# First tap of the convolution taken on VectorE from the raw copy instead of on ScalarE from the bank, with new orders of work

## The chip, the cores and the metric

One core of a Trainium2 chip runs the whole program. The metric is the device time of one execution in microseconds (us). The engines are TensorE (PE, with its weight loads as PEld), VectorE (DVE), ScalarE (ACT), GpSimd (POOL) and SyncE (SP), which here issues every DMA. Each runs its own instructions in order and waits on semaphores for the others.

## What is computed

One layer: a layernorm with modulation, a gated delta-rule attention over chunks, a second layernorm and a small mixture of experts. The change touches the attention's front, which is a depthwise causal convolution of four taps over time, followed by silu:

```python
xc = jnp.swapaxes(qkv, 1, 2)
yc = jax.lax.conv_general_dilated(xc, conv_w[:, None, :], (1,), [(K - 1, 0)], feature_group_count=conv_dim)
qkv = jax.nn.silu(jnp.swapaxes(yc, 1, 2))
...
M = jnp.where(stril, jnp.einsum('bhncd,bhnmd->bhncm', k_beta, k) * decay, 0.0)
T = jax.scipy.linalg.solve_triangular(eye + M, jnp.broadcast_to(eye, M.shape), lower=True)
...
v_new = v_i - jnp.einsum('bhcd,bhde->bhce', kcd_i, state)
state = state * jnp.exp(g_last)[..., None, None] + jnp.einsum('bhcd,bhce->bhde', k_i * ..., v_new)
```

There are 2 sequences of 1024 tokens, 16 key heads with 2 value heads each, and a head has 128 channels. Everything is float32 but for parts of the triangular inverse.

## The kernel before, in words

The program has three parts. The first (layernorm, gates) and the last (second layernorm, experts) are not touched. The middle is 32 "halves", one for each key head and sequence. A half has two stages, and the kernel overlaps stage B of one half with stage A of the next. A first half has stage A only, then a loop with two halves in its body runs 15 times, then one more full half, and a last one with stage B only.

The work of a half is cut into steps, and each engine has its own list of them in the table `ORDER`; the engine goes through its list strictly in that order. Nothing else sets the order. The steps that the text speaks of, by their names in the lists:

- **Stage A.** `P.k`, `P.q`, `P.v0`, `P.v1`: TensorE projects a tile of 128 channels x 1024 tokens in two PSUM banks (L682), and ScalarE reads each bank twice: once scaled by the last tap into the tile itself (L862) and once as it is into `raw`, three columns in (L863). There are two banks, `pp0` and `pp1`, which all such steps use in turn, so a step can fill its bank only when the step two before it has had its bank read. `conv.k` to `conv.v1`: VectorE adds the three other taps from shifted views of `raw`, one instruction of 128x1024 each (L1015), and ScalarE then does silu in place (L868). `R` and `K` transpose k to tokens and back round the norm (`norm_k`: L1023, L1026, POOL L1217, L1028). `decay` is the matrix of decays (DVE L1042, ACT L885, POOL L1223). `S.q` is the square sum of q. `KK.0` to `KK.3` multiply k and q with k and apply decays and gates (PE L722, DVE L1054 and L1058, ACT L914, POOL L1236). Four DMAs then store the result, one gathers its diagonal blocks (`NB`), and step `D` on VectorE inverts these (L1068 to L1118). ScalarE transposes, and SyncE writes the inverses and places them with sixteen small DMAs (L617). `X.l.g` and `M.l.g` (levels l = 1 to 3, groups g = 0, 1) build the full inverse from them: PE L741, DVE L1127, ACT L926, POOL L1260, PE L763 and L766, ACT L937 or L943, DVE L1137.
- **Stage B.** For each chunk c of 128 tokens, `Ba.c` (PE L779, L780; DVE R L1145; ACT L954), `Bb.c` (PE L790; ACT L963), `Bc.c` (PE L799, L801; DVE S L1154 and o L1165; ACT L970; POOL L1282 to L1288) and `Be.c` (DVE L1174). A chunk's `Ba` needs the state S of the chunk before, so this is a chain through four engines. `Z` (PE L811), `O` (PE L819, ACT L985) and `Y` (PE L828, DVE L1183) are the gate, the transposed output and the last product.

Two of the waits that the change touches, as the kernel before has them (a step of the convolution counts 3 on the semaphore `s_conv`, 12 for a half):

```python
act.wait_ge(s_conv, h.A(12, 3 * i + 3))      # silu of tile i, on ScalarE
pool.wait_ge(s_conv, h.A(12, 12))            # step I, which reuses raw, on GpSimd
```

Of the kernel before, what the change touches and what calls it, by code (L numbers as in the profile page):

```python
# [27 lines left out]
ALU = mybir.AluOpType  # L28
ACT = mybir.ActivationFunctionType
AX_X = mybir.AxisListType.X  # L30

P = 128
BATCH, SEQ, DM = 2, 1024, 256
# [10 lines left out]
TAPS = 4  # L44
# [14 lines left out]
BLK = 512  # L59
# [3 lines left out]
TILE_COL = {"q": 0, "k": 1, "v0": 2, "v1": 3}  # L63
# [4 lines left out]

ORDER = {
# [5 lines left out]
    "act":  # L75
# [4 lines left out]
    "dve":  # L80
# [3 lines left out]
    "pool":  # L84
        "norm_k decay Bc.0 Bc.1 Bc.2 zero.0 KK.0 I.0 KK.1 I.1 Bc.3 KK.2 zero.1 Bc.4 KK.3 X.1.0 Bc.5 X.1.1 X.2.0 "
        "Bc.6 X.2.1 Bc.7 X.3.0 cols X.3.1",
}


# [74 lines left out]
def build(nc, d_x, d_wqkv, d_wz, d_wo, d_conv, d_wba, d_dt, d_alog, d_norm, d_c, d_wmod,  # L164
# [5 lines left out]
    with ExitStack() as keep:  # L170
# [324 lines left out]
        with ExitStack() as c2:  # L495
# [341 lines left out]
            def _(act):  # L837
# [5 lines left out]
                def step(h, s):  # L843
                    kind, a, b = s[0], h.pa, h.pb
                    if kind == "P":
                        i = TILES.index(s[1])
                        if i >= 2 or h.later:
                            act.wait_ge(s_conv, h.A(12, 3 * i - 3))
                        if i == 0:
                            act.wait_ge(ld_w[a], h.loads_a(48))  # L850
                            if h.later:
# [1 line left out]
                                act.wait_ge(half_done["pe"], h.before())  # L853
                        if i == 2 and h.later:
                            act.wait_ge(s_ttf, h.A(2, 0))
                        t = {"k": qk[a][:, 1, :], "q": qk[a][:, 0, :], "v0": vT[:, 0, :], "v1": vT[:, 1, :]}[s[1]]
                        w = cw[a][:, TILE_COL[s[1]], TAPS - 1:TAPS]
                        for hf in range(2):
                            ps, done = content(h, (*s, hf))
                            at = TAPS - 1 + hf * BLK  # L860

                            nc.scalar.activation(t[:, hf * BLK:(hf + 1) * BLK], ps[:], ACT.Copy, scale=w)  # L862
                            nc.scalar.activation(raw[i % 2][:, at:at + BLK], ps[:], ACT.Copy).then_inc(done, 1)  # L863
                    elif kind == "conv":
                        i = TILES.index(s[1])
                        act.wait_ge(s_conv, h.A(12, 3 * i + 3))
                        t = {"k": qk[a][:, 1, :], "q": qk[a][:, 0, :], "v0": vT[:, 0, :], "v1": vT[:, 1, :]}[s[1]]
                        nc.scalar.activation(t, t, ACT.Silu).then_inc(s_silu2, 1)  # L868
                        if i == 1:
# [123 lines left out]
            def _(dve):  # L993
# [9 lines left out]
                def step(h, s):  # L1003
                    kind, a, b = s[0], h.pa, h.pb
                    if kind == "conv":
# [2 lines left out]
                            written(h, ("P", s[1], hf))  # L1008
                        t = {"k": qk[a][:, 1, :], "q": qk[a][:, 0, :], "v0": vT[:, 0, :], "v1": vT[:, 1, :]}[s[1]]
                        w = cw[a][:, TILE_COL[s[1]], :]  # L1010
                        for j in range(1, TAPS):
                            if j > 1:
                                dve.wait_ge(s_conv, h.A(12, 3 * i + j - 1))
                            k = TAPS - 1 - j
                            v.scalar_tensor_tensor(t, raw[i % 2][:, k:k + SEQ], w[:, k:k + 1], t, ALU.mult,  # L1015
                                                   ALU.add).then_inc(s_conv, 1)
# [193 lines left out]
            def _(pool):  # L1210
                g_ = nc.gpsimd

                def step(h, s):
# [35 lines left out]
                        g_.memset(t, 0.0).then_inc(s_zero, 1)  # L1249
                    elif kind == "I":  # L1250
                        g = s[1]
                        pool.wait_ge(s_conv, h.A(12, 12))
                        waited_alone(pool)
                        g_.tensor_copy(XF[g], ipat[:, 0, :].unsqueeze(1).to_broadcast([P, GU, 64])).then_inc(s_xi, 1)
                    elif kind == "X":
                        _, l, g = s
                        x = (l - 1) * NG + g
                        size = SIZES[l - 1]
                        pool.wait_ge(s_xh, h.A(NX, x + 1))
                        g_.tensor_tensor(blocks(XI[l - 1], size, 0, 1, 0),  # L1260
                                         XF[g].rearrange("p u (q e) -> p u q e", e=size),
                                         blocks(XI[l - 1], size, 0, 0, 0), ALU.subtract).then_inc(s_xl, 1)
                        if l < LV:
                            pool.wait_ge(s_xl, h.A(NX, x + 1))
                            waited_alone(pool)
                            g_.tensor_copy(XF[g], ipat[:, l, :].unsqueeze(1).to_broadcast([P, GU, 64])
                                           ).then_inc(s_xi, 1)
                        if l == LV:
                            us = slice(g * GU, (g + 1) * GU)
                            pool.wait_ge(s_tlo, h.A(NLO, NLO - 2 + 2 * g))  # L1270
                            if h.later:
                                pool.wait_ge(half_done["pe"], h.before())
                            g_.tensor_tensor(TT[a][:, us, 0:64], TT16[:, 0, us, 0:64], TT16[:, 1, us, 0:64],
                                             ALU.add).then_inc(s_ttf, 1)
                    elif kind == "Bc":
                        c = s[1]
                        pool.wait_ge(s_osq, h.B(8, c + 1))
                        if c >= 2:
                            pool.wait_ge(s_on, h.B(8, c - 1))
                        f = ff[c % 2]  # L1280
                        waited_alone(pool)
                        g_.tensor_scalar(f[:, 0], oss[c % 2][:], rq2[b][:, c:c + 1], float(HD * EPS_RMS),  # L1282
                                         ALU.mult, ALU.add).then_inc(s_f, 1)
                        pool.wait_ge(s_f, h.B(24, 3 * c + 1))
                        g_.tensor_tensor(f[:, 1], f[:, 0], neghalf[:, 0:RATIO], ALU.pow).then_inc(s_f, 1)
                        pool.wait_ge(s_f, h.B(24, 3 * c + 2))
                        waited_alone(pool)
                        g_.tensor_scalar(f[:, 2], f[:, 1], rq[b][:, c:c + 1], float(np.sqrt(HD)), ALU.mult,  # L1288
                                         ALU.mult).then_inc(s_f, 1)
# [258 lines left out]
```

## Time and profile before

| | us |
|---|---|
| three runs | 3745.39, 3756.58, 3760.86; median 3756.58 |
| the profiled execution | 3775.28, with a span of 3773.7 |
| busy on PE / DVE / ACT / POOL | 2961.1 (78%) / 2309.3 (61%) / 2042.7 (54%) / 1297.5 (34%) |
| chunk 7 of the first and of the last half | 276.1 and 3359.4, 31 halves apart |

The shares are means over the span. The halves fill it from about 101 us to about 3362 us; before and after them stand the untouched parts. So what the change is worth has to be read inside one half. The text takes the half from 994.8 us to 1096.5 us and looks at the next one beside it, since the two halves of a loop body don't take the same time. In the timelines a row is: start in us, its length in us, engine, line, operation, output<-inputs, shape, number of instructions merged, and in brackets how long the engine stood idle before it and what ended that. Rows of different engines overlap.

### The profile page before, as it was taken

The page shows a single profiled execution, that of the slowest core. Times are in us where ns is not written, and L with a number is a line of the kernel's source. Part 1 is how long each engine was busy: PE and PEld are TensorE (multiplying, and loading weights), DVE is VectorE, ACT ScalarE, POOL GpSimd, SP SyncE. Part 2 cuts the span into 40 slices and gives each one's busy share as a digit, 9 for nine tenths or more (in the row PEclk, how much of TensorE's full clock was granted, in tenths as well). Part 3 has the DMA queues.
Part 4 walks back from the last instruction along what each step waited for, and adds up shares of the span by engine and source line. Part 5 has one row for each costly group of instructions (what it writes and reads, how often), then busy time and mean ns, then how long its engine had stood idle before and what let it go on. Part 6 is the DMA issues. An engine that isn't in the chain of part 4 may idle for free. (4 is left out here: it accounts for less than half of the span.)

```text
span 3773.7 us, 67905 instructions
## 1 busy us (share of the span) xinstructions
PE 2961.1 (78%) x22030; PEld 2047.7 (54%) x22030; DVE 2309.3 (61%) x5043; ACT 2042.7 (54%) x4785; POOL 1297.5 (34%) x1606
## 2 busy tenths in 40 slices
PE   5578777878777878777787878787787777757999
PEld 4355555555555555555555556555555555544433
DVE  3566666766666666667666766676756676623222
ACT  1466566666566656566665666566656566630110
POOL 0244343334443444444343433344434444410000
PEclk7699898999899999999988998899989899987999
DMA  1211111111111111111111111111111111120000
GB/s 51 60 42 42 42 42 30 40 40 42 41 36 37 42 43 42 42 30 42 42 42 31 41 38 42 42 42 35 40 39 42 43 42 36 19 84 0 6 6 11
DMA packets 461875, 142.28 MB, mean 38 GB/s; under 512 B 360089, under 2 KB 443289, under 8 KB 456628
## 3 DMA queue, kind: packets, MB, share of 16 engines
q1 hardware_dynamic: 461492, 137.43, 15.1%
q8 instruction: 209, 3.42, 0.4%
q14 instruction: 174, 1.43, 0.2%
HBM read 92.54 MB, written 44.83 MB: 36 GB/s over the span
## 5 line engine op out<-in xcount | busy, mean ns | idle before, releaser
L682 PE MATMUL pp<-hT,wq 128*128 128x512 f32 x1024 | 508.9, 637 | 60.8 <-ACT zs L977 43.1
L779 PE MATMUL bk<-S,qk 128*128 128x256 f32 x512 | 195.2, 467 | 231.7 <-DVE S L1154 171.8
L682 PEld LDWEIGHTS pp<-hT,wq 128*128 128x128 f32 x1024 | 205.6, 210 | 288.6 <-issue 188.0
L1217 POOL TENSOR_TENSOR rk<-ssk,expo 128x8 f32<-128x8 f32 x32 | 53.3, 1666 | 880.9 <-DVE ssk L1026 880.9
L1145 DVE SCALAR_TENSOR_TENSOR R<-bk,neg,vs 128x128 f32<-128x128 f32 x512 | 155.6, 345 | 325.8 <-PE bk L780 325.8
L1260 POOL TENSOR_TENSOR XI<-raw,XI 128x512 f16<-128x512 f32 x192 | 222.1, 1157 | 331.9 <-ACT XI L926 330.2
L1282 POOL TENSOR_SCALAR ff<-oss,rq 128x2 f32<-128x2 f32 x256 | 99.3, 388 | 625.3 <-ACT t L970 610.3
L790 PE MATMUL bk<-R,TT 128*128 128x128 f32 x1024 | 181.7, 303 | 165.5 <-ACT t L954 163.3
L1015 DVE SCALAR_TENSOR_TENSOR vT<-raw,cw,vT 128x1024 f32<-128x1024 f32 x192 | 291.8, 1520 | 9.3 <-ACT raw L863 4.8
L811 PE MATMUL pp<-wz,hT 128*128 128x256 f32 x1024 | 278.8, 421 | 10.8 <-ACT vs L905 10.8
L954 ACT ACTIVATE t<-bk,eg 128x128 f32<-128x128 f32 x512 | 159.4, 363 | 230.4 <-DVE R L1145 230.4
L790 PEld LDWEIGHTS bk<-R,TT 128*128 128x128 f32 x1024 | 146.3, 202 | 245.4 <-ACT t L954 93.7
L1015 DVE SCALAR_TENSOR_TENSOR qk<-raw,cw,qk 128x1024 f32<-128x1024 f32 x192 | 246.3, 1283 | 48.4 <-ACT raw L863 43.8
L828 PE MATMUL pp<-onT,wo 128*128 128x512 f32 x512 | 259.2, 642 | 0.9 <-ACT onT L985 0.9
L1154 DVE SCALAR_TENSOR_TENSOR S<-S,egl,bo 128x128 f32<-128x128 f32 x448 | 134.3, 341 | 192.6 <-PE bo L801 192.6
L779 PEld LDWEIGHTS bk<-S,qk 128*128 128x128 f32 x512 | 86.9, 209 | 277.7 <-DVE S L1154 202.6
L722 PE MATMUL pp<-qk 128*128 128x256 f32 x512 | 162.4, 457 | 95.2 <-DVE gb L1058 54.8
L811 PEld LDWEIGHTS pp<-wz,hT 128*128 128x128 f32 x1024 | 206.1, 212 | 46.4 <-ACT vs L905 18.2
L970 ACT ACTIVATE t<-o 128x128 f32<-128x128 f32 x512 | 153.6, 307 | 125.9 <-DVE o L1165 125.9
L1174 DVE SCALAR_TENSOR_TENSOR on<-o,ff,zs 128x128 f32<-128x128 f32 x512 | 208.2, 457 | 13.0 <-DVE gb L1058 7.6
L766 PE MATMUL tb<-vT,XI 128*128 128x64 f16 x4608 | 204.3, 200 | 2.5 <-ACT TT L943 1.4
L963 ACT ACTIVATE yl<-bk,slc 128x128 f32<-128x128 f32 x512 | 159.6, 366 | 85.2 <-PE bk L790 85.2
(213 smaller groups left out, 7162.6 us busy)
## 6 DMA issues: line engine op xcount, KB each, us to landing
gb<-gate_rows SPq DMA_DIRECT2D x32, 1024.0 KB, 5.0
n_rows<-gb SPq DMA_DIRECT2D x128, 256.0 KB, 2.3
wq<-in_wqkv SPq DMA_DIRECT2D x32, 512.0 KB, 3.3
wz<-in_wz SPq DMA_DIRECT2D x32, 256.0 KB, 3.3
wo<-in_wo SPq DMA_DIRECT2D x32, 256.0 KB, 4.1
block_inverses<-WH SPq DMA_DIRECT2D x64, 128.0 KB, 1.8
NB<-n_rows SPq DMA_DIRECT2D x32, 128.0 KB, 3.1
Tw<-block_inverses SPq DMA_DIRECT2D x256, 16.0 KB, 2.8
```

What stands on the lines that cost most here:

```text
L682: last = mm(ps[:], wq[a][:, kt, co:co + HD], hT[:, kt, at:at + BLK], start=(kt == 0), stop=(kt == KT - 1))
L722: last = mm(ps[:, j * 256:(j + 1) * 256], qk[a][:, 1, c * CH:(c + 1) * CH], qk[a][:, :, c * CH:(c + 1) * CH], start=True, stop=True)
L766: last = mm(tb[:, cols], xi[:, z, u, :], blocks(TT16, size, g, t, 1)[:, u], **flags)
L779: mm(bk[:, 0:256], qk[b][:, 1, c * CH:(c + 1) * CH], S[:], start=True, stop=True)
L790: last = mm(bk[:, r * HD:(r + 1) * HD], TT[b][:, 2 * c + r, :], R[:, r * HD:(r + 1) * HD], start=True, stop=True)
L811: last = mm(ps[:, j * 256:(j + 1) * 256], hT[:, kt, at:at + CH], wz[b][:, kt, :], start=(kt == 0), stop=(kt == KT - 1))
L828: last = mm(ps[:], wo[b][:, r, nt * P:(nt + 1) * P], onT[:, r, :], start=(r == 0), stop=(r == RATIO - 1))
L954: last = nc.scalar.activation(t1[c % 2][:, r * HD:(r + 1) * HD], bk[:, 256 + r * HD:256 + (r + 1) * HD], ACT.Copy, scale=eg[b][:, 2 * c + ...
L963: last = nc.scalar.activation(t[:, r * HD:(r + 1) * HD], bk[:, r * HD:(r + 1) * HD], ACT.Copy, scale=k[:, 2 * c + r:2 * c + r + 1])
L1015: v.scalar_tensor_tensor(t, raw[i % 2][:, k:k + SEQ], w[:, k:k + 1], t, ALU.mult, ALU.add).then_inc(s_conv, 1)
L1174: last = v.scalar_tensor_tensor(on[(c // 2) % 2][:, c % 2, r * HD:(r + 1) * HD], o[c % 2][:, r * HD:(r + 1) * HD], ff[c % 2][:, 2, r:r + 1 ...
L1260: g_.tensor_tensor(blocks(XI[l - 1], size, 0, 1, 0), XF[g].rearrange("p u (q e) -> p u q e", e=size), blocks(XI[l - 1], size, 0, 0, 0), AL ...
```

## The change

ScalarE no longer writes the scaled tile in step `P`; it only copies the bank to `raw`. VectorE gets a fourth instruction in step `conv`, ahead of its three: a tensor_scalar of 128x1024 that multiplies `raw` by the last tap into the tile. The counts on `s_conv` go from 3 to 4 for a tile, and the waits that protect the tile from being overwritten early move from ScalarE to VectorE. All four lists of `ORDER` are replaced.

```diff
-        "Ba.0 P.k Bb.0 P.q Bc.0 Ba.1 R.0 R.1 Bb.1 Z.0 P.v0 Bc.1 S.q K.0 Ba.2 K.1 KK.0 KK.1 Bb.2 KK.2 KK.3 Bc.2 P.v1 "
+        "Ba.0 P.k Bb.0 P.q Bc.0 Ba.1 R.0 R.1 Bb.1 Z.0 Bc.1 P.v0 Ba.2 S.q K.0 K.1 Bb.2 Z.1 Bc.2 KK.0 Ba.3 KK.1 KK.2 "
...
-                            act.wait_ge(s_conv, h.A(12, 3 * i - 3))
+                            act.wait_ge(s_conv, h.A(16, 4 * i - 4))
...
-                        t = {"k": qk[a][:, 1, :], "q": qk[a][:, 0, :], "v0": vT[:, 0, :], "v1": vT[:, 1, :]}[s[1]]
-                        w = cw[a][:, TILE_COL[s[1]], TAPS - 1:TAPS]
                         for hf in range(2):
                             ps, done = content(h, (*s, hf))
                             at = TAPS - 1 + hf * BLK
-
-                            nc.scalar.activation(t[:, hf * BLK:(hf + 1) * BLK], ps[:], ACT.Copy, scale=w)
                             nc.scalar.activation(raw[i % 2][:, at:at + BLK], ps[:], ACT.Copy).then_inc(done, 1)
...
-                        act.wait_ge(s_conv, h.A(12, 3 * i + 3))
+                        act.wait_ge(s_conv, h.A(16, 4 * i + 4))
...
+                        if i == 0:
+                            dve.wait_ge(ld_w[a], h.loads_a(48))
+                            if h.later:
+                                dve.wait_ge(half_done["pe"], h.before())
+                        if i == 2 and h.later:
+                            dve.wait_ge(s_ttf, h.A(2, 0))
+                        v.tensor_scalar(t, raw[i % 2][:, TAPS - 1:TAPS - 1 + SEQ], w[:, TAPS - 1:TAPS], None,
+                                        ALU.mult).then_inc(s_conv, 1)
                         for j in range(1, TAPS):
-                            if j > 1:
-                                dve.wait_ge(s_conv, h.A(12, 3 * i + j - 1))
+                            dve.wait_ge(s_conv, h.A(16, 4 * i + j))
...
-                        pool.wait_ge(s_conv, h.A(12, 12))
+                        pool.wait_ge(s_conv, h.A(16, 16))
```

What the lists do is seen in the instructions. First VectorE in the loop body, from the end of `conv.q` to the first `KK`, before the change (L1154 and L1165 are `Bc`, L1145 is `Ba`):

```order
L1015 SCALAR_TENSOR_TENSOR qk<-raw,cw,qk 128x1024
...
L1023 TENSOR_REDUCE ssk<-N 128x8
...
L1028 TENSOR_TENSOR ktok<-ktok,rk 128x1024
L1154 SCALAR_TENSOR_TENSOR S<-S,egl,bo 128x128 x2
...
L1165 TENSOR_TENSOR o<-t,bo 128x256
...
L1015 SCALAR_TENSOR_TENSOR vT<-raw,cw,vT 128x1024
...
L1145 SCALAR_TENSOR_TENSOR R<-bk,neg,vs 128x128 x2
...
L1054 TENSOR_TENSOR att<-pp,gb 128x512
```

and the same place after it (three lines are added above, so the lines are 3 higher; L1013 is the new instruction):

```order
L1018 SCALAR_TENSOR_TENSOR qk<-raw,cw,qk 128x1024
...
L1177 SCALAR_TENSOR_TENSOR on<-o,ff,zs 128x128 x2
L1157 SCALAR_TENSOR_TENSOR S<-S,egl,bo 128x128 x2
...
L1026 TENSOR_REDUCE ssk<-N 128x8
...
L1031 TENSOR_TENSOR ktok<-ktok,rk 128x1024
L1148 SCALAR_TENSOR_TENSOR R<-bk,neg,vs 128x128 x2
...
L1013 TENSOR_SCALAR vT<-raw,cw 128x1024
...
L1018 SCALAR_TENSOR_TENSOR vT<-raw,cw,vT 128x1024
...
L1157 SCALAR_TENSOR_TENSOR S<-S,egl,bo 128x128 x2
...
L1057 TENSOR_TENSOR att<-pp,gb 128x512
```

`Bc.1` and `Be.0` now stand between `conv.q` and `norm_k`, and `Bc.2` ahead of `KK.0`; `Ba.3` comes between `KK.0` and `KK.1`.

Second, TensorE where the first product of the full inverse (`X.1`, L741) starts, before:

```order
L779 MATMUL bk<-S,qk 128x256
L780 MATMUL bk<-S,qk 128x256
...
L741 MATMUL tx<-Tw,N 128x64 x48
L790 MATMUL bk<-R,TT 128x128 x2
L819 MATMUL pp<-identity,on 128x128 x4
...
L763 MATMUL ta<-XI,vT 128x64 x16
```

and after:

```order
L819 MATMUL pp<-identity,on 128x128 x4
L779 MATMUL bk<-S,qk 128x256
L780 MATMUL bk<-S,qk 128x256
L790 MATMUL bk<-R,TT 128x128 x2
...
L741 MATMUL tx<-Tw,N 128x64 x24
L799 MATMUL bo<-yl,ktok 128x256
L801 MATMUL bo<-y,att 128x128 x2
L741 MATMUL tx<-Tw,N 128x64 x24
```

`O.1` (L819) and `Bb.6` (L790) now stand ahead of `X.1.0`, and `Bc.6` between the two groups.

Third, TensorE at the end of the half, before:

```order
L819 MATMUL pp<-identity,on 128x128 x8
...
L741 MATMUL tx<-Tw,N 128x64 x16
...
L766 MATMUL tb<-vT,XI 128x64 x24
...
L828 MATMUL pp<-onT,wo 128x512 x4
...
L766 MATMUL tb<-vT,XI 128x64 x24
```

and after:

```order
L828 MATMUL pp<-onT,wo 128x512 x2
...
L741 MATMUL tx<-Tw,N 128x64 x16
...
L766 MATMUL tb<-vT,XI 128x64 x24
L828 MATMUL pp<-onT,wo 128x512 x2
...
L766 MATMUL tb<-vT,XI 128x64 x24
```

One of the two last `Y` (L828) has moved ahead of `X.3.1`, and `O.2` and `O.3` ahead of `X.3.0`.

## Rows read from the trace of the kernel before

**Rows 1.** Page, busy time; then one line's instructions: VectorE's memset of S.
```profile
PE 2961.1 (78%) x22030; PEld 2047.7 (54%) x22030; DVE 2309.3 (61%) x5043; ACT 2042.7 (54%) x4785; POOL 1297.5 (34%) x1606
...
L1160 DVE MEMSET S<- x32: 272/272/272, 276.1 to 3359.4; 128x256 f32 x32
```

**Rows 2.** Busy time by stretch: PE, PEld, DVE, ACT, POOL, clock, DMA, GB/s.
```profile
994.80:1036.00 41.20, 33.05 (x124) 21.67 (x125) 29.60 (x64) 29.39 (x58) 8.20 (x9) 0.88 0.12 34
1036.00:1067.80 31.80, 23.80 (x98) 17.92 (x96) 19.44 (x50) 16.40 (x48) 14.77 (x17) 0.84 0.27 38
1067.80:1096.50 28.70, 25.71 (x435) 19.94 (x433) 17.48 (x35) 15.74 (x41) 17.52 (x24) 0.94 0.08 30
...
1134.70:1163.60 28.90, 20.70 (x97) 15.65 (x96) 19.43 (x50) 16.38 (x48) 14.82 (x17) 0.94 0.22 30
```

**Rows 3.** Single lines: count, ns min/median/max, first and last start.
```profile
L862 ACT ACTIVATE qk<-pp,cw x128: 687/687/688, 105.2 to 3209.3; 128x512 f32<-128x512 f32 x128
...
L1015 DVE SCALAR_TENSOR_TENSOR vT<-raw,cw,vT x192: 1274/1285/2003, 125.1 to 3246.8; 128x1024 f32<-128x1024 f32 x192
...
L248 DVE TENSOR_SCALAR hT<-xc,mod x8: 807/808/812, 48.9 to 3413.3; 128x1024 f32<-128x1024 f32 x8
...
L1116 DVE TENSOR_SCALAR WH<-W x32: 295/994/1000, 157.8 to 3257.6; 128x256 f16<-128x256 f32 x32
```

**Rows 4.** Timeline of VectorE, from conv.k to the solve D.
```profile
1003.87 3.93 DVE L1015 SCALAR_TENSOR_TENSOR qk<-raw,cw,qk 128x1024 f32<-128x1024 f32 x3 [3.02 <-ACT raw L863]
...
1016.19 1.22 DVE L1023 TENSOR_REDUCE ssk<-N 128x8 f32<-128x1024 f32 x1 [2.21 <-ACT N L873]
...
1021.39 5.34 DVE L1015 SCALAR_TENSOR_TENSOR vT<-raw,cw,vT 128x1024 f32<-128x1024 f32 x3
...
1034.73 1.12 DVE L1058 SCALAR_TENSOR_TENSOR gb<-pp,nsc,gb 128x128 f32<-128x128 f32 x4
1036.10 1.14 DVE L1174 SCALAR_TENSOR_TENSOR on<-o,ff,zs 128x128 f32<-128x128 f32 x4 [0.25 <-DVE gb L1058]
...
1039.69 0.61 DVE L1145 SCALAR_TENSOR_TENSOR R<-bk,neg,vs 128x128 f32<-128x128 f32 x2 [1.61 <-PE bk L780]
1040.22 3.92 DVE L1015 SCALAR_TENSOR_TENSOR vT<-raw,cw,vT 128x1024 f32<-128x1024 f32 x3
1044.37 0.61 DVE L1154 SCALAR_TENSOR_TENSOR S<-S,egl,bo 128x128 f32<-128x128 f32 x2 [0.24 <-PE bo L801]
...
1046.20 0.61 DVE L1145 SCALAR_TENSOR_TENSOR R<-bk,neg,vs 128x128 f32<-128x128 f32 x2 [0.90 <-PE bk L780]
1046.73 0.28 DVE L1068 TENSOR_SCALAR NB<-NB 128x256 f32<-128x256 f32 x1
```

**Rows 5.** Timeline of GpSimd, decay in the same half.
```profile
1022.43 3.22 POOL L1223 TENSOR_SCALAR_AFFINE_SELECT gb<-gb 128x1024 f32<-128x1024 f32 x2 [3.07 <-ACT gb L885]
```

**Rows 6.** Timeline of SyncE's queue.
```profile
1038.22 0.36 SPq L604 DMA_DIRECT2D NB<-n_rows  x1
...
1057.17 4.03 SPq L617 DMA_DIRECT2D Tw<-block_inverses  x8
```

**Rows 7.** DMA issues: KB each, median us to landing.
```profile
NB<-n_rows SPq DMA_DIRECT2D x32, 128.0 KB, 3.1
Tw<-block_inverses SPq DMA_DIRECT2D x256, 16.0 KB, 2.8
```

**Rows 8.** Timeline of TensorE, end of the half.
```profile
1060.89 3.62 PE L811 MATMUL pp<-wz,hT 128*128 128x256 f32 x8
...
1067.80 1.56 PE L741 MATMUL tx<-Tw,N 128*128 128x64 f16 x48
1069.32 0.71 PE L790 MATMUL bk<-R,TT 128*128 128x128 f32 x4
1069.90 0.66 PE L819 MATMUL pp<-identity,on 128*128 128x128 f32 x4
...
1088.65 0.63 PE L819 MATMUL pp<-identity,on 128*128 128x128 f32 x4 [2.61 <-DVE on L1174]
```

More of the change, by code:

```diff
@@ L70 @@
     "pe":
[3 rows of a table removed]
[3 rows of a table added]
         "M.3.1",
     "act":
[4 rows of a table removed]
[4 rows of a table added]
     "dve":
[3 rows of a table removed]
[3 rows of a table added]
     "pool":
-        "norm_k decay Bc.0 Bc.1 Bc.2 zero.0 KK.0 I.0 KK.1 I.1 Bc.3 KK.2 zero.1 Bc.4 KK.3 X.1.0 Bc.5 X.1.1 X.2.0 "
-        "Bc.6 X.2.1 Bc.7 X.3.0 cols X.3.1",
+        "Bc.0 norm_k decay Bc.1 KK.0 Bc.2 zero.0 I.0 cols KK.1 KK.2 Bc.3 zero.1 Bc.4 I.1 KK.3 X.1.0 Bc.5 Bc.6 X.1.1 "
+        "X.2.0 Bc.7 X.2.1 X.3.0 X.3.1",
 }
```

18 rows, old and new, of the table ORDER are left out of this document.

## The prediction

> **What bounds the kernel now.** I read the page's busy times first: PE is at 78% and no engine is full, so no engine's total sets the time [rows 1]. VectorE's memset of S runs once in each half with a stage B; first and last start are 3083.3 us and 31 halves apart, so a half takes 99.46 us [rows 1]. What I look for is who waits inside one half. The table by stretches cuts the half in three, at the start of the block solve's data being ready and at the first inverse product: 41.2 us, 31.8 us and 28.7 us [rows 2]. In the first, DVE and ACT are busy 29.6 and 29.4 us and PE 33.05; in the third PE is busy 25.71 of 28.70 us. So the first stretch is a chain through DVE, ACT and PE, and the third is nearly TensorE's own length. The second is the chain KK, DMA, solve, DMA, with stage B beside it. Then I read the timelines along that chain: conv.k starts when `raw` is there, after 3.02 us of idle time; conv.v0 lies between norm_k and KK; KK.3 ends at 1035.85; the solve starts at 1046.73 [rows 4].
>
> **What goes.** ScalarE's scaled reads: 256 instructions (8 in a half, 32 halves; the row for q and k shows half of them) at 687 ns make 176 us of ACT, 5.5 us in each half [rows 3]. ACT is not what ends the time, so of this only what stands in front of a waited-for result counts. In conv.k the last scaled read stands ahead of the last copy to `raw`, so `raw` is ready 0.69 us sooner. For conv.q VectorE is still in conv.k, and for conv.v0 still in norm_k, so there it gives nothing. The rest of the 5.5 us is slack on ACT.
>
> **What comes.** 128 tensor_scalar of 128x1024 on VectorE. The trace of before has none at this place. The nearest row is the layernorm's last step, the same shape from SBUF to SBUF with float32 scalars: 808 ns [rows 3]. I take 0.81 us: 3.2 us in a half, 104 us in all. From below it is bound by 0.7 us (a somewhat simpler operation than that row's two); from above by the three-operand form of the same shape at 1.29 us, or 2.0 us, the longest of that form, which it reached beside GpSimd's work [rows 3].
>
> That neighbour matters. The three taps of conv.v0 take 5.34 us where conv.v1's take 3.92, and GpSimd's decay runs from 1022.43 to 1025.65 beside the former [rows 4, 5]. A small tensor_scalar of 256 columns (L1116) takes 994 ns where one of the same columns (L1068) takes 0.28 us: 0.71 us of being held up [rows 3, 4]. I price this at nothing in the forecast, since the new instruction starts ahead of the taps that already suffer, and give it a case of its own below.
> The Trainium skill, page "SBUF — State Buffer", section "SBUF: two separate sides", says that VectorE and GpSimd share one pair of ports under an exclusive lock, which a VectorE operation in a two-port mode takes for its whole length, the later one being fully blocked. By that rule the new instruction both can be held and can hold GpSimd, which speaks against the change. The trace's 994 ns agrees with the first; a holding of GpSimd no row here isolates.
>
> **First stretch, to KK.3.** On DVE's chain: conv.k +0.81 -0.69 = +0.12; conv.q +0.81; conv.v0 +0.81. Moved in ahead of KK.3: Bc.2 (0.93 us, as chunk 3's, from 1044.37 until the idle time of 0.90 ahead of 1046.20) and Ba.3 (0.53, from 1039.69 to 1040.22) [rows 4]. Moved out: Bc.1, 0.93, which now fills the 2.21 us in which DVE waits for the squares ahead of norm_k [rows 4]. Sum +2.3 us: KK.3 ends near 1038.1.
>
> **To the solve.** Before, Be.0, Be.1 (1.14), Bc.2, a wait of 1.61, Ba.3, conv.v1 (3.92), Bc.3, a wait of 0.90 and Ba.4 lie between KK.3 and the solve: 10.9 us [rows 4]. Now it is Be.1, Be.2 (1.14), Bc.3 (0.93), conv.v1 (3.92 + 0.81 = 4.73) and Ba.4 (0.53): 7.3 us, and the work between is now done ahead. That gives 1045.5; with the same sort of handoffs (0.3 to 1.3 us, above all P.v1's second bank, which waits for KK.3) I take the solve as unmoved at 1046.7. Does its data come in time? NB was issued 2.37 us after KK.3's end and lands 3.1 us later [rows 6, 7]: 5.5 us after KK.3, so at 1043.6. It has 3 us in hand, where before it had 5.4. This is the cover of the first stretch: past it every us on KK.3 costs one.
>
> **To X.1.0.** Before, it starts at 1067.80; its DMAs (eight, issued until 1061.2, landing 2.8 us after issue) are there at 1064.0 [rows 6 to 8]. So it is TensorE's order, and not the DMA, that sets it. Now Bb.6 stands ahead, which has to wait for R and the scaled read of Ba.6: before, it ended about 1069.9. O.1 (0.66 us) fits in the wait for S ahead of Ba.6 [rows 8]. Be.2 no longer lies between solve and Bc.4, which brings stage B forward by 0.57 us (half of 1.14) [rows 4]. X.1.0 starts at 1069.3, which is **1.5 us later**.
>
> **Third stretch.** PE's 25.71 us of work lose Bb.6 (0.58) and O.1 (0.66): 24.5 us. Idle time was 2.99, of which 2.61 is one wait of O.3 for Be.7 [rows 2, 8]; now Be.7 is done before X.2.1, O.2 and O.3 stand after it, and one Y covers the last chain. I leave 1.0 us of waits. So 25.5 us where 28.7 were, **3.2 us less**, and the half ends 1.7 us sooner.
>
> **Sum.** 31 x 1.7 = 53 us less. The first half has no stage B to fill with and no Be to take out: +3.2 - 0.7 = +2.5. Net -50: the profiled execution would go from 3775.3 to 3725. That execution lies 18.7 us above the median of the runs, 3756.6, and against that median the time is **3707 us**.
>
> **The rivals.**
> *The clock helps as well.* The same second stretch takes 31.80 us at a granted clock of 0.84 in one half and 28.90 us at 0.94 in the next [rows 2]; Z.3, eight matmuls of 256 columns, takes 3.62 us at 1.2 GHz [rows 8]. TensorE had waited before it. If stage B further ahead keeps it at 2.4 GHz in both, 15 halves give 2.9 us each: 44 more, 3663. For it: less idle time in stretch three. Against: the gap behind Bc.4, while DVE solves, is as it was.
> *Nothing is left.* The lists were written so that TensorE finds less to do between the X and M steps. If the waits I put at 1.0 us are 2.7, because each level goes through DVE, ACT and GpSimd and has fewer B steps to hide behind, the 1.7 us are gone; or if the good halves fall to the lower clock too (+2.9 in 16 halves, 46 us). Then 3750 to 3760.
> *DVE becomes the bound: slower.* If the new instruction costs as much as a tap (1.29, +0.48 on three of the four: 1.4 us) and is held by GpSimd in two of the four places (2 x 0.71 = 1.4), and KK.3, later by that, uses up the 3 us of cover so that another 0.6 comes through, it is +3.4 - 1.7 = +1.7 us in a half, 53 us: 3809. It decides from about 1.3 us an instruction on. The 808 ns of the like row speaks against it, the 5.34 us beside decay for it.
>
> **Chances.** Forecast 0.44, clock helps 0.18, nothing left 0.22, slower 0.16. The forecast's own range is 3680 to 3735; with the other cases, leaving out half of the slower case and a little of the best, 3655 to 3785. A measurement of this kernel can tell about 0.5% (19 us) from no change. Faster by more: 0.44 + 0.18 and a little of the third, 0.65; within: 0.20; slower: 0.15.
>
> **What would show it.** Right: a tensor_scalar of about 0.81 us four times in a half; ACT's busy time down by about 176 us and DVE's up by about 104; the solve at the same distance from the half's start (51.9 us); X.1.0 about 1.5 us later after the solve's start than 21.1 us; from X.1.0 to the last M about 25.5 us, without O.3's wait of 2.6 us; the memsets of S 97.8 us apart. Wrong: the solve waiting for the NB gather; tensor_scalar rows over 1.3 us; TensorE waiting in several places for GpSimd or ACT between X and M, or at 1.2 GHz in a place where it was not.

## The result, and the profile after

| | before | after |
|---|---|---|
| median of the runs, us | 3758.72 (4 runs) | 3622.17 (3615.73 to 3627.65, 4 runs) |
| ratio | | 0.9637, 95% interval 0.9597 to 0.9677 |
| span of the profiled execution | 3773.7 | 3617.8 |

The change makes the kernel 3.6% faster, 137 us. The prediction had the direction but forecast 3707 us, 50 us less, with a range down to 3655. The page of after, busy time, which answers to [rows 1], then the memset of S and the lines of the convolution, which answer to [rows 1, 3]:

```profile
PE 2923.6 (81%) x22030; PEld 2034.4 (56%) x22030; DVE 2377.9 (66%) x5171; ACT 1902.1 (53%) x4529; POOL 1299.6 (36%) x1606
...
L1163 DVE MEMSET S<- x32: 272/272/272, 269.3 to 3206.2; 128x256 f32 x32
...
L1013 DVE TENSOR_SCALAR qk<-raw,cw x64: 742/746/755, 108.5 to 3061.6; 128x1024 f32<-128x1024 f32 x64
L1013 DVE TENSOR_SCALAR vT<-raw,cw x64: 753/904/1574, 125.5 to 3093.3; 128x1024 f32<-128x1024 f32 x64
...
L1018 DVE SCALAR_TENSOR_TENSOR vT<-raw,cw,vT x192: 1283/1285/1289, 127.1 to 3096.7; 128x1024 f32<-128x1024 f32 x192
```

ACT is busy 141 us less: the removed reads add up to 176, but in before each of them still ran when the next read of the same bank began, and the busy time counts an overlap once. DVE is busy 69 us more, although the new instructions add up to 106; VectorE's taps of v0 and v1 take 45 us less than in before. A half now takes (3206.2 - 269.3) / 31 = 94.74 us where it took 99.46: 4.72 us less, 146 us in all. Of the other 10 us between the spans, 6.8 lie ahead of the first memset and 3 behind the last.

One half of after by stretch, cut at the first matmul of the half, at KK.3's end, at X.1.0 and at the last M, answering to [rows 2] (columns as there):

```profile
1048.00:1088.30 40.30, 35.44 (x148) 24.25 (x148) 33.71 (x75) 29.25 (x65) 11.52 (x15) 0.96 0.15 47
1088.30:1115.40 27.10, 16.80 (x80) 13.00 (x81) 20.16 (x47) 13.61 (x38) 14.20 (x16) 0.87 0.26 33
1115.40:1139.30 23.90, 23.15 (x428) 18.08 (x427) 15.71 (x31) 14.85 (x37) 14.78 (x21) 1.00 0.15 48
```

The last stretch is the one to see: 23.90 us with PE busy 23.15 and a granted clock of 1.00, where it was 28.70 us with 25.71 busy at 0.94. TensorE has 0.75 us of idle time left in it, where it had 2.99. This is a half with the full clock; on average over the 30 halves of the loop the stretch takes 24.72 us, 24.23 of them busy and 2.68 at the lower clock, where in before it took 28.78, 25.48 and 3.19. The middle one has the lower clock (0.87) and PE busy only 16.8 of 27.1 us.

A half is not like the next, since the two of a loop body differ. So the experiments are compared by a table that takes the trace of each kernel and averages over the 30 halves of the loop. Times are in us from the half's first R (VectorE's first instruction of stage B) to: the end of KK.3, the start of the solve D, the solve's end, S of chunk 5 updated (Bc.5), VectorE's first instruction of X.1.0, and the next half's first R. It was worked out from the starts and ends of those instructions; S.5 and X.1.0 are starts:

```
                      KK.3 end   solve   solve end     S.5    X.1.0   next half
before                  37.44    48.35     56.93     66.22    69.13    100.26
after                   39.64    47.57     55.84     63.09    68.33     95.27
tap_old_lists           39.79    51.41     60.02     67.71    70.64    102.48
oldtap_new_lists        39.22    46.94     55.20     62.46    67.84     94.44
old_front_new_back      39.68    51.18     59.80     68.75    73.70    100.52
new_front_old_back      39.64    47.57     55.83     62.28    65.90     98.28
before_warm             37.57    48.02     56.61     63.62    66.59     98.83
newlists_warm_v         39.01    46.72     55.02     62.27    67.43     94.20
newlists_x10_early      38.58    46.30     54.56     61.82    64.46     93.67
newlists_x11_early      38.92    46.63     54.89     62.14    64.80     93.19
newlists_y11_late       39.12    46.83     55.10     62.35    67.87     95.83
newlists_z2_early       39.21    46.92     55.18     63.21    65.84     95.45
newlists_z2_warm        38.77    46.49     54.76     62.01    64.67     93.74
newtap_x10_early        39.42    47.35     55.62     62.88    65.53     95.20
tap_twice               42.03    50.75     59.01     66.28    71.14     97.85
```

(The average leaves out the last boundary, so it stands some 0.5 to 0.8 us above the interval by the memsets. Each row is one execution. The five traces with the old tap, the new lists and the same order up to KK.3 have its end at 38.58 to 39.22, so differences of up to 0.6 us between two rows are not read as effects by themselves.)

The kernel before to the kernel after: the solve starts 0.78 us sooner, X.1.0 0.80 us sooner, and the stretch behind X.1.0 goes from 31.13 to 26.94 us, 4.19 less.

### The profile page after: what moved, and what is told of

Same layout as the page of the kernel before. It is cut to its first block and busy times, and to the rows that moved or that the text cites. A ratio compares the mean times of both kernels' runs of the same rounds, so it can differ in the third digit from the quotient of the medians.

```text
span 3617.8 us, 67688 instructions
## 1 busy us (share of the span) xinstructions
PE 2923.6 (81%) x22030; PEld 2034.4 (56%) x22030; DVE 2377.9 (66%) x5171; ACT 1902.1 (53%) x4529; POOL 1299.6 (36%) x1606
## 3 DMA queue, kind: packets, MB, share of 16 engines
q14 instruction: 174, 1.43, 0.1%
## 5 line engine op out<-in xcount | busy, mean ns | idle before, releaser
L682 PE MATMUL pp<-hT,wq 128*128 128x512 f32 x1024 | 497.5, 626 | 21.8 <-DVE XI L1207 16.0
L790 PE MATMUL bk<-R,TT 128*128 128x128 f32 x1024 | 203.6, 331 | 111.5 <-ACT t L950 109.3
L790 PEld LDWEIGHTS bk<-R,TT 128*128 128x128 f32 x1024 | 170.0, 229 | 186.8 <-DVE R L1148 86.0
L859 ACT ACTIVATE raw<-pp 128x512 f32<-128x512 f32 x256 | 148.7, 593 | 237.3 <-PE pp L682 237.2
L1177 DVE SCALAR_TENSOR_TENSOR on<-o,ff,zs 128x128 f32<-128x128 f32 x512 | 197.3, 431 | 114.6 <-POOL ff L1291 95.7
L713 PE MATMUL pp<-identity,vT 128*128 128x128 f32 x512 | 114.1, 383 | 178.9 <-ACT vT L864 178.9
L1018 DVE SCALAR_TENSOR_TENSOR vT<-raw,cw,vT 128x1024 f32<-128x1024 f32 x192 | 246.7, 1285 | 6.9
L828 PE MATMUL pp<-onT,wo 128*128 128x512 f32 x512 | 249.4, 610 | 0.9 <-ACT onT L981 0.9
L1130 DVE COPY_PREDICATED raw<-lmask,tx 128x512 f32<-128x512 uint8 x192 | 140.9, 734 | 121.1 <-issue 106.7
L741 PEld LDWEIGHTS tx<-Tw,N 128*128 128x128 f16 x4608 | 182.7, 104 | 58.7 <-issue 48.1
L1288 POOL TENSOR_TENSOR ff<-ff,neghalf 128x2 f32<-128x2 f32 x256 | 201.7, 788 | 21.3
```

Source lines behind the costliest of these rows:

```text
L682: last = mm(ps[:], wq[a][:, kt, co:co + HD], hT[:, kt, at:at + BLK], start=(kt == 0), stop=(kt == KT - 1))
L741: last = mm(tx[g][:, u * 64:(u + 1) * 64], N16[:, n, g * GU + u, :], blocks(T16, size, g, t, 0)[:, u], start=(k == 0 and u == 0), stop=(k ...
L790: last = mm(bk[:, r * HD:(r + 1) * HD], TT[b][:, 2 * c + r, :], R[:, r * HD:(r + 1) * HD], start=True, stop=True)
L828: last = mm(ps[:], wo[b][:, r, nt * P:(nt + 1) * P], onT[:, r, :], start=(r == 0), stop=(r == RATIO - 1))
L1177: last = v.scalar_tensor_tensor(on[(c // 2) % 2][:, c % 2, r * HD:(r + 1) * HD], o[c % 2][:, r * HD:(r + 1) * HD], ff[c % 2][:, 2, r:r + 1 ...
```

## The experiments

Ratios are to the kernel before on the same chip, with 95% intervals; medians in us. "Old tap" means the step's code as before.

### Tap and lists apart

`tap_old_lists` has the new code and `ORDER` as before; `oldtap_new_lists` the old code and the new `ORDER`:

```diff
-ORDER = <the four new lists>
+ORDER = <the four old lists>      # in the changed kernel: tap_old_lists
...
-ORDER = <the four old lists>
+ORDER = <the four new lists>      # in the kernel before: oldtap_new_lists
```

> The new tap on VectorE with the four old lists. Theory L (the new lists give the gain, the tap only moves work): VectorE is in the chain at conv.k, conv.q and conv.v0 and ahead of the solve at conv.v1, so 0.75 us minus the copy's lead each: about +1.5 to +2.4 us in each of 31 halves, ratio to before 1.012 to 1.020. Theory T (ScalarE's freed 5.5 us in a half are the gain, the lists add little): ratio 0.965 to 0.98.

> The old double read of the bank on ScalarE with the four new lists. Theory L: VectorE has 3 us less in a half, ScalarE 5.5 us more, at places where ScalarE has idle time (it waits for P's matmuls before each copy), so the ratio to before is as good as the change's or nearly, 0.955 to 0.975. Theory T: the gain is gone, ratio 0.99 to 1.01. If both parts are needed together, it lies between, about 0.98.

Measured: `tap_old_lists` 3843.4 us, **1.0219** (1.0184 to 1.0254); `oldtap_new_lists` 3594.5 us, **0.9550** (0.9512 to 0.9589). Theory T falls and theory L holds in kind; its ranges were 1.012 to 1.020, a little under the first ratio, and 0.955 to 0.975, at whose edge the second lies. The change has two parts of opposite sign: the lists take away 4.5%, and the new tap gives back 0.9 points in the new lists, 2.2% in the old ones. In the table the tap costs 2.22 us of a half in the old lists and 0.83 in the new. In the old lists it shows in full in the solve's start, which comes 3.06 us later (48.35 to 51.41) for four instructions of 0.75; in the new ones that start moves by only 0.63. That the half of the old lists grows by less than 3.06 goes with the clock: TensorE's Z.3, of which more below, is slow in 6 of the 30 halves of `tap_old_lists` and in 15 of before, and the steps from S.4 to S.5 take 1.6 us less.

### The lists, front and back

Both have the new tap. The lists are cut behind Bc.5 on TensorE, Bb.5 on ScalarE, Ba.5 on VectorE and ahead of X.1.0 on GpSimd; steps on different sides of the cut in the two (KK.3 on ScalarE, cols on GpSimd) stay where the front has them.

```diff
 "pe":  <old up to Bc.5>
-       Ba.6 X.1.0 X.1.1 Bb.6 O.1 M.1.0 Bc.6 X.2.0 M.1.1 Ba.7 ...
+       O.1 Ba.6 Bb.6 X.1.0 Bc.6 X.1.1 Ba.7 M.1.0 Y.0.1 Bb.7 ...      # old_front_new_back
...
 "pe":  <new up to Bc.5>
+       Ba.6 X.1.0 X.1.1 Bb.6 O.1 M.1.0 Bc.6 X.2.0 M.1.1 Ba.7 ...      # new_front_old_back
```

> New tap; lists old up to Bc.5 on TensorE (Bb.5 on ScalarE, Ba.5 on VectorE, before X.1.0 on GpSimd) and new from there on. The trace of after has the stretch from X.1.0 to the next half 5 us shorter, everything ahead of it some 0.5 to 2 us. Theory B (the back part gives the gain): 4 us less there and some 2 us more in the front through the tap, ratio 0.975 to 0.985. Theory F (the front, which hands over further advanced B work, gives the gain): ratio 1.00 to 1.015.

> New tap; lists new up to the same cut and old behind it. Theory B: the front alone keeps the half as long as before or gains under 1 us, ratio 0.99 to 1.0. Theory F: ratio 0.965 to 0.98.

Measured: `old_front_new_back` 3785.3 us, **1.0049** (1.0032 to 1.0067); `new_front_old_back` 3711.6 us, **0.9866** (0.9838 to 0.9894). Against `tap_old_lists`, the new back alone is worth 1.7 points, the new front alone 3.5, both 5.8. So theory B is wrong, although the stretch behind X.1.0 is where the two traces differ most; theory F has the first ratio within its range (1.00 to 1.015) and misses the second (0.965 to 0.98), since both parts are needed. By the table the front takes 3.84 us off the solve's start and the back 5.0 to 5.4 us off the stretch behind X.1.0, but with the new back X.1.0 itself starts 2.4 to 3.1 us later (65.90 to 68.33, and 70.64 to 73.70), so that its net is 2.0 to 3.0 us. What the back takes away is TensorE's idle time: from X.1.0 to the last M it is on average 4.02 us in `tap_old_lists` and 0.80 with the new back, 4.70 in `new_front_old_back` and 0.49 in after.

### Does the clock matter, and where

In the traced half of before Z.3 took 3.62 us [rows 8], after a gap behind Bc.4. In the 30 loop halves of before Z.3 takes more than 2.5 us in 15 of them, in after in none. `before_warm` fills the gap in the kernel before; `newlists_warm_v` fills the other large gap, ahead of V.0, in the new lists with the old tap:

```diff
                         last.then_inc(s_cfull, 1)
+                        if c == 4:                                   # before_warm
+                            pe.wait_ge(s_tlo, h.A(NLO, 0))
+                            for _ in range(3):
+                                mm(ta[:], ident, hT[:, 0, 0:BLK], start=True, stop=True)
...
+                        if s[1] == 0 and h.later:                    # newlists_warm_v, ahead of V.0
+                            pe.wait_ge(s_tlo, h.A(NLO, 0))
+                            for _ in range(5):
+                                mm(ta[:], ident, hT[:, 0, 0:BLK], start=True, stop=True)
```

> The kernel before, with three extra matmuls of 512 columns (results unused) on TensorE behind Bc.4, in the gap in which VectorE solves. Theory C (the slower clock behind this gap stretches Ba.5, Bb.5, Z.3 and Bc.5 and so the chain to X.1.0): the granted clock there stays at 2.4 GHz and the half gets 1 to 2 us shorter, ratio to before 0.98 to 0.99. Rival (the clock is a bystander; the chain is VectorE's and the DMAs'): ratio 0.998 to 1.005.

> Old tap and new lists, with five such extra matmuls ahead of V.0, where TensorE waits 5.5 us for the last silu. Theory C says that in the new lists the low clock falls where TensorE's next results are not waited for (the solve on VectorE is the chain), so keeping it up gives little: ratio to before 0.950 to 0.957 where the same kernel without them has 0.955. Rival (every low stretch costs alike): 0.935 to 0.945.

Measured: `before_warm` 3729.1 us, **0.9903** (0.9871 to 0.9934); `newlists_warm_v` 3590.6 us, **0.9551** (0.9505 to 0.9597) where `oldtap_new_lists` had 0.9550. Theory C holds in both (0.98 to 0.99, just at the edge, and 0.950 to 0.957). TensorE's timeline in `before_warm` (L807 is the extra work, L815 is Z.3):

```profile
1041.58 2.74 PE L807 MATMUL ta<-hT,identity 128*128 128x512 f32 x6
1044.68 0.70 PE L779 MATMUL bk<-S,qk 128*128 128x256 f32 x2 [0.36 <-DVE S L1158]
...
1047.72 1.89 PE L815 MATMUL pp<-wz,hT 128*128 128x256 f32 x8
...
1056.54 0.63 PE L763 MATMUL ta<-XI,vT 128*128 128x64 f16 x16 [1.63 <-issue]
```

Z.3 takes 1.89 us, at 2.4 GHz, and X.1.0 comes 2.54 us sooner in the table (69.13 to 66.59). Work that is thrown away makes the kernel 1% faster. But only 1.43 us of the 2.54 reach the half's end: TensorE now waits 1.63 us ahead of M.1.0, whose second set of DMAs was issued after the first and is not there sooner; the page of rows names no releaser for this wait, so that it is those DMAs is an inference. The granted clock is the lower one in 16.7% of the time of the loop in before, 16.0% in after (467.6 and 446.7 of the 2800 us from 300 to 3100, from the clock record); its amount hardly changed. Its place did. The gap of after, and what follows it, on TensorE:

```profile
1090.74 0.59 PE L780 MATMUL bk<-S,qk 128*128 128x256 f32 x2
1096.89 1.97 PE L713 MATMUL pp<-identity,vT 128*128 128x128 f32 x8 [5.55 <-ACT vT L864]
1098.65 1.06 PE L790 MATMUL bk<-R,TT 128*128 128x128 f32 x4
...
1103.65 0.60 PE L713 MATMUL pp<-identity,vT 128*128 128x128 f32 x4
1105.03 0.70 PE L779 MATMUL bk<-S,qk 128*128 128x256 f32 x2 [0.77 <-DVE S L1157]
...
1108.12 1.89 PE L811 MATMUL pp<-wz,hT 128*128 128x256 f32 x8
```

TensorE idles 5.55 us and then runs V.0 and Bb.4 at 1.2 GHz (V.0 and V.1: 1.97 us; before: 1.04 us for two such banks). But these results are waited for by nobody while VectorE solves, until 1104.4. When the chain needs TensorE again, at 1105, it is at 2.4 GHz, and Z.3 takes 1.89 us. That is why filling that gap gave nothing, though it brought the share at the lower clock down from 16.0% in `oldtap_new_lists` to 8.7%. In before, the filled gap took it from 16.7% to 8.2%, nearly the same, and there it was worth 1%.

### Terms of the back

All three with the old tap and the new lists:

```diff
-"pe":  ... O.1 Ba.6 Bb.6 X.1.0 Bc.6 X.1.1 ...
+"pe":  ... O.1 Ba.6 X.1.0 Bb.6 Bc.6 X.1.1 ...        # newlists_x10_early
+"pe":  ... O.1 Ba.6 X.1.0 X.1.1 Bb.6 Bc.6 ...        # newlists_x11_early
...
-"pe":  ... M.2.1 Y.1.1 X.3.1 M.3.0 Y.1.0 M.3.1       "dve": ... M.2.1 Y.1.1 X.3.1 Y.1.0
+"pe":  ... M.2.1 X.3.1 M.3.0 Y.1.1 Y.1.0 M.3.1       "dve": ... M.2.1 X.3.1 Y.1.1 Y.1.0      # newlists_y11_late
```

> Old tap and new lists, but X.1.0 ahead of Bb.6 on TensorE. If Bb.6 ahead of X.1.0 delays the end by what it delays X.1.0 (the prediction's term of 1.5 us): 1 us less in a half, ratio 0.945. If the third stretch is TensorE's own work, only the idle time that X.1.0 now fills counts: 0.3 to 0.7 us, 0.949 to 0.952. If later B steps are put back by it, 0.955 or more.

> Old tap and new lists, but Y.1.1 put back behind M.3.0 on TensorE and behind X.3.1 on VectorE, as it stood before. If the last chain X.3.1, M.3.1 is what ends the half, with Y as filler, moving Y.1.1 back makes the half 1 to 1.8 us longer, ratio 0.965 to 0.973. If TensorE is full there in either order, 0.955.

> Old tap, new lists, X.1.0 and X.1.1 both ahead of Bb.6 (as the old list had them). X.1.1 then stands between Ba.6 and Bb.6, where the wait that X.1.0 does not fill is 0.6 us: if TensorE's wait there is worth anything, 0.945 to 0.948 against 0.948; if stage B is held by it, 0.948 to 0.952.

Measured: `newlists_x10_early` 3566.8 us, **0.9481** (0.9437 to 0.9525); `newlists_y11_late` 3631.5 us, **0.9639** (0.9592 to 0.9687); `newlists_x11_early` 3564.7 us, **0.9493** (0.9459 to 0.9526), not to be told from `newlists_x10_early`. That run lies between two of its expected values (0.945, and 0.949 to 0.952), and its interval overlaps that of `oldtap_new_lists` (0.9512 to 0.9589) a little, so its gain of 0.7 points is likely and not certain. `newlists_y11_late` lies just under the 0.965 to 0.973 of its first case, with the half longer by the 1 to 1.8 us that were expected. Moving Y.1.1 back makes a half 1.39 us longer: as filler it is worth that much of the back's gain. Its trace shows the last chain uncovered, with TensorE idle ahead of X.3.1 for ScalarE:

```profile
1042.31 0.40 PE L766 MATMUL tb<-vT,XI 128*128 128x64 f16 x8
1043.39 1.13 PE L741 MATMUL tx<-Tw,N 128*128 128x64 f16 x24 [0.68 <-ACT Tw L937]
1044.71 0.87 PE L766 MATMUL tb<-vT,XI 128*128 128x64 f16 x24 [0.19 <-DVE vT L1137]
```

X.1.0 early moves X.1.0 by 3.38 us (67.84 to 64.46) and the half by 0.77 us, 0.64 of which are already there at the solve's start, ahead of the move in the half, and within the spread between rows. So X.1.0's start, by itself, is worth next to nothing.

The same move in the changed kernel, new tap included:

> The changed kernel with X.1.0 ahead of Bb.6 on TensorE. Old tap with new lists gained 0.7% by this move (0.955 to 0.948), because X.1.0 fills a wait and starts 3.4 us sooner. If the gain does not hang on the tap: 0.9637 goes to 0.955 to 0.958. If the DMAs, which are later here with the later solve, hold X.1.0: 0.960 to 0.964.

Measured: 3614.7 us, **0.9617** (0.9584 to 0.9651), against the change's 0.9637 (0.9597 to 0.9677): no difference that can be told. The expectation that the gain would carry over (0.955 to 0.958) is missed. The other range, 0.960 to 0.964, is met, but not for its reason: the DMAs don't hold X.1.0, which comes 2.80 us sooner, and the half is 0.07 us shorter. From X.1.0 to the last M TensorE takes 27.13 us on average instead of 24.72: 1.63 of the 2.41 are idle time, and 0.78 work, as Bb.6 now lies within.

### Z.2 moved into the gap

```diff
-"pe":  ... P.v1 Ba.4 V.0 V.1 Bb.4 V.2 Bc.4 Z.2 V.3 ...     "act": ... Bc.3 conv.v1 Ba.4 ... V.2 Z.2 D V.3
+"pe":  ... P.v1 Ba.4 Z.2 V.0 V.1 Bb.4 V.2 Bc.4 V.3 ...     "act": ... Bc.3 Z.2 conv.v1 Ba.4 ... V.2 D V.3
```

on `newlists_x10_early`. Useful work goes where TensorE idles; by busy time alone one would expect a gain.

> Old tap, new lists, X.1.0 early, and Z.2 ahead of V.0 on TensorE and ahead of the last silu on ScalarE, in the 5.5 us in which TensorE waits for that silu. If the solve on VectorE is the chain there, TensorE's 1.9 us less work behind it give nothing or little: 0.946 to 0.948. If stage B behind V is on the path: 0.935 to 0.942.

Measured: 3621.2 us, **0.9632** (0.9600 to 0.9664), a loss of 1.5 points against 0.9481, or 1.8 us of a half. Neither expectation, nothing or a gain, is met. Its TensorE timeline, in a half where it is plainest:

```profile
1010.86 0.60 PE L713 MATMUL pp<-identity,vT 128*128 128x128 f32 x4
1014.26 1.22 PE L779 MATMUL bk<-S,qk 128*128 128x256 f32 x2 [2.80 <-DVE S L1154]
...
1017.69 1.22 PE L790 MATMUL bk<-R,TT 128*128 128x128 f32 x4 [0.51 <-ACT t L954]
1018.70 3.62 PE L811 MATMUL pp<-wz,hT 128*128 128x256 f32 x8
```

The gap has only moved: it is now 2.80 us behind V.3, and Ba.5, Bb.5 and Z.3 run at 1.2 GHz, as in before [rows 8]. To tell the clock from the place, the last run keeps the place and fills this gap with three extra matmuls (as in `before_warm`, ahead of Ba.5):

> As newlists_z2_early (0.9632, where TensorE idles 2.8 us ahead of Ba.5 and then runs Ba.5 to Bc.5 at 1.2 GHz), with three extra matmuls of 512 columns (results unused) ahead of Ba.5. If the low clock is what cost the 1.8 us of a half that moving Z.2 brought, the ratio comes back to 0.943 to 0.950 and Z.3 takes 1.9 us. If moving Z.2 cost it by its place in the order (banks, ScalarE's order), it stays at 0.960 to 0.966.

Measured: 3572.8 us, **0.9494** (0.9457 to 0.9531). TensorE's timeline in it, from Ba.5 (L783) on; L794 is Bb.5, L815 is Z.3:

```profile
998.15 0.59 PE L784 MATMUL bk<-S,qk 128*128 128x256 f32 x2
...
1000.11 0.71 PE L794 MATMUL bk<-R,TT 128*128 128x128 f32 x4 [0.92 <-ACT t L958]
1000.66 1.89 PE L815 MATMUL pp<-wz,hT 128*128 128x256 f32 x8
```

The loss is gone, and the expected 0.943 to 0.950 is met. The place is the same and the extra matmuls compute nothing that is used, so what cost the 1.5 points was the clock. Not all of it passes through Z.3, however: of the 30 halves only 4 have a slow Z.3 in `newlists_z2_early`. The table spreads the 1.7 us between the two over all parts (0.43 to the solve, 0.74 from there to X.1.0, 0.54 behind); with the extra matmuls the lower clock takes 10.1% of the time from 300 to 3100 us instead of 14.7%. The first and the last of the three parts are no larger than the spread between rows. Which of the slow stretches costs how much was not measured one by one.

### The tap's price once more

`tap_twice` issues the new instruction twice (the same result), and counts 5 on `s_conv`:

```diff
+                        v.tensor_scalar(t, raw[i % 2][:, TAPS - 1:TAPS - 1 + SEQ], w[:, TAPS - 1:TAPS], None,
+                                        ALU.mult).then_inc(s_conv, 1)
+                        dve.wait_ge(s_conv, h.A(20, 5 * i + 1))
```

> The changed kernel with the new tensor_scalar issued twice in each tile (the same result), so four more of 0.75 us in a half. If VectorE's work ahead of the solve is on the path one to one (three or four of the four), +2.2 to +3.0 us in a half, ratio to before 0.987 to 0.996. If half of it lies in waits, as the step from the old tap to the new one in these lists suggests (+0.83 us in a half for the first four), +0.8 to 1.6 us, 0.971 to 0.979.

Measured: 3699.3 us, **0.9841** (0.9807 to 0.9876), 2.58 us of a half for four instructions of 0.75 us at least. So more of VectorE's work is on the path almost one to one, and the expectation of half of it was wrong; the 2.2 to 3.0 us of the other one are met, though its ratio, 0.987 to 0.996, lies above what 2.2 to 3.0 us in 31 halves come to (about 0.982 to 0.988). Why the first four cost only 0.83 us is not shown. The change takes ScalarE's reads away at the same time, and if the first four were as dear as the second four, these reads would give back 2.58 - 0.83 = 1.75 us of each half, an estimate. The rival is that the first four fill waits of VectorE that are gone for the second; no run here has the reads gone without the tap, or the tap with the reads kept. In the old lists no such gift is seen ahead of the solve (3.06 us later for 3.0 of work).

## Why the prediction was wrong

**The sign and the mechanism of the tap: right.** 0.81 us was forecast from the layernorm's row, 0.746 was measured beside no GpSimd work. It was to add work to VectorE's chain and to find ScalarE's reads mostly off the path. By itself it makes the kernel slower, in the old lists and the new. ACT's busy time fell by 141 us and DVE's rose by 69, where 176 and 104 were forecast.

**KK.3 at +2.3 us: right in the number, by luck.** The table has +2.20. The sum had 1.74 from the tap and 0.53 from the order. Measured in the new lists, the order alone (old tap) gives 1.1 to 1.8 and the tap between 0.2 and 1.1, by the spread of the traces; in the old lists the tap alone gives 2.35. Both terms were wrong, and their errors cancel.

**"The solve as unmoved": wrong by 0.78 us.** The sum itself gave 1045.5 instead of 1046.7, and was then filled up with 1.2 us of handoffs. The trace has 7.93 us from KK.3's end to the solve where the sum had 7.3. The NB gather did not hold the solve: VectorE goes straight from Ba.4 into it, in every half of the loop and in all fifteen traces.

**"X.1.0 starts 1.5 us later": the step that failed most.** It starts 0.80 us sooner. The part of the term that stands for the new order behind S of chunk 5 was near: from S.5 to X.1.0 it is 5.24 us where it was 2.91, 2.33 more, and the sum had 2.07 (1.5 + 0.57). What was mis-sized is how far ahead stage B is when it comes there. The prediction let only Be.2's 0.57 us count. S of chunk 5 is ready 3.13 us sooner (66.22 to 63.09): 1.09 from the solve's end, 0.56 from Be.2, and 1.48 in the steps from S.4 to S.5. The first two are plain sums. The last is the clock, less a loss that the prediction hadn't seen. In before these steps take 8.22 us on average. With nothing but the gap filled (`before_warm`) they take 5.93, and in `new_front_old_back`, where Z.3 is never slow, 5.93 as well: the clock is worth 2.29 us. In after they take 6.73. The 0.8 us between are Be.4, which the new list puts ahead of Bc.5 on VectorE: TensorE has done its part of Bc.5 at 1110.90, and VectorE is in Be.4 until 1111.7.

```profile
1109.84 1.95 DVE L1177 SCALAR_TENSOR_TENSOR on<-o,ff,zs 128x128 f32<-128x128 f32 x2 [2.51 <-POOL ff L1291]
1111.71 0.59 DVE L1157 SCALAR_TENSOR_TENSOR S<-S,egl,bo 128x128 f32<-128x128 f32 x2
...
1110.29 0.61 PE L801 MATMUL bo<-y,att 128*128 128x128 f32 x4
```

The prediction had this clock as a rival of its own, with 2.9 us in 15 halves, and spoke against it that the gap behind Bc.4 is as it was. It isn't: in the new lists Z.2 and V.3 stand behind Bc.4 and reach to within 0.8 us of Ba.5 (V.3 until 1104.25, Ba.5 at 1105.03). The new table `ORDER` had this, in a part that the lines quoted under the change don't show; the gap was read from the trace of before and not worked out for after.

**The delay was also charged at full price.** Where X.1.0 comes later it costs next to nothing: 2.8 us sooner gave 0.07 us in the changed kernel. In a stretch that is TensorE's own length, what counts is the work left and the idle time in it, not when one of its steps starts.

**The third stretch at 25.5 us: right in kind, 0.8 us too long.** The average over the 30 halves is 24.72 us. The work is 24.23 us, 1.25 less than in before, which is Bb.6 and O.1 (1.24); the sum had 24.5. The waits are 0.49 us where the sum had 1.0, and where before had 3.30. The half shown, with 23.9 us, is better than the average by its clock: Y.1.0 and Y.1.1, right behind O.3's wait in before, took 4.72 us there, and take 1.96 each now, with 23.15 us of work and 0.75 of waits in all.

```profile
1129.75 1.11 PE L819 MATMUL pp<-identity,on 128*128 128x128 f32 x8
1130.70 1.06 PE L741 MATMUL tx<-Tw,N 128*128 128x64 f16 x24
...
1133.36 1.96 PE L828 MATMUL pp<-onT,wo 128*128 128x512 f32 x4
1135.16 0.86 PE L741 MATMUL tx<-Tw,N 128*128 128x64 f16 x24
1135.86 0.86 PE L766 MATMUL tb<-vT,XI 128*128 128x64 f16 x24
1136.56 1.96 PE L828 MATMUL pp<-onT,wo 128*128 128x512 f32 x4
```

These rows of after answer to [rows 8]: O.2 and O.3 run together with no wait, and one Y stands before and one behind X.3.1 and M.3.0.

**The sum.** Forecast -1.7 us in a half, measured -4.99 in the table: -0.78 to the solve (forecast 0), -0.02 from there to X.1.0 (forecast +1.5), -4.19 behind (forecast -3.2). The first half, forecast 2.5 us longer, ends 1.8 us sooner (VectorE's first R at 192.4 us instead of 194.2). **The rivals.** "The clock helps as well" was the nearest and right in kind; its 3663 us, 41 us too many, still lacked the 0.8 us to the solve and the rest of the waits. "DVE becomes the bound" has a true core, as the 2.58 us for four more instructions show, but its point of decision, NB's late landing, is not where it happens.

**VectorE's long instructions beside GpSimd's work.** The prediction priced this at nothing. The stretching moved to other instructions. The taps of conv.v0 no longer meet the decay (median and longest 1.285 and 1.289 us; [rows 3] had 2.003). What meets it now is norm_k's product, of the same shape in both kernels; first after, then before:

```profile
L1031 DVE TENSOR_TENSOR ktok<-ktok,rk x32: 2105/2106/2107, 123.5 to 3071.8; 128x1024 f32<-128x1024 f32 x32
```

```profile
L1028 DVE TENSOR_TENSOR ktok<-ktok,rk x32: 1224/1224/1227, 123.9 to 3222.3; 128x1024 f32<-128x1024 f32 x32
```

and the tap of conv.v0 behind it (1.05 us in the traced half instead of 0.75). 1.4 us of stretching became 0.88 + 0.3. L1116 (WH), 994 ns in before, takes 294 in after. But Be.4, in its new place, meets GpSimd's L1257 and L1239: its two instructions take 0.78 and 1.24 us in every half of the loop, where those of Be.3 just before take 0.34 each, and this is what holds Bc.5 by the 0.8 us above. No run puts Be.4 back alone.

## What to carry to other kernels

A change that comes with newly fitted orders is two changes. Run each part alone: here the part that gives the change its name costs 0.9% and the orders beside it give 4.5%; the best version measured, old tap, new lists and X.1.0 early, stands at 0.9481 (X.1.1 early too, 0.9493, can't be told from it) against the change's 0.9637.

Ask of every gap of TensorE what runs behind it. Nearly the same share of time at the lower clock cost 1% in one place and nothing in another, and moving useful work into the harmless gap opened one ahead of the chain and cost 1.5%. In a stretch that an engine fills, count work and idle time, not the start of single steps.

## What the runs showed of the hardware

Matmuls whose results are thrown away made the kernel 1% faster, by holding the clock at 2.4 GHz where the chain comes back to TensorE (Z.3: 1.89 us instead of 3.62), and 1.4 points faster in `newlists_z2_warm` against `newlists_z2_early`. The tensor_scalar of 128x1024 with one operation took 746 ns where the one with two, in the layernorm, took 808. Beside GpSimd's work a VectorE instruction of 128x128 took up to 1.24 us instead of 0.34.
